# Own slot tables for every chunk's feed-forward work in a fused attention and feed-forward kernel

## The chip, the core and the metric

The kernel runs on one core of a Trainium2 chip. The metric is device time in microseconds (us) of one execution; the median of the runs shown counts. TensorE (PE), VectorE (DVE), ScalarE (ACT), GpSimd (POOL) and SyncE (SP) each work through a queue of their own in program order and meet at semaphores.

## The reference

The input is 2 sequences of 1024 tokens with 128 features. One transformer layer with the norm behind each half is computed in float32:

```
q, k, v = split(x @ w_qkv)                  # 16 heads of 8
q, k = rope(rmsnorm(q)), rope(rmsnorm(k))
a = softmax(q @ k.T / sqrt(8)) @ v
x1 = layernorm(x + a @ w_proj + b_proj)
h = silu(w1 x1) * (w2 x1)                   # 512 hidden features, each product with a scale per row
h = gelu(h1 h);  h = gelu(h2 h)
out = layernorm(x1 + w3 h)
```

## The kernel before

**Chunks and steps.** The 2048 tokens go in four chunks of 512 queries. A chunk has 32 steps: 4 groups of 4 heads, by 8 tiles of 128 keys. A step `s` is, on PE, two pairs of logits matmuls, here called L`s`a and L`s`b (each two heads, contraction over 32 rows, written to one of three PSUM tiles of two banks); on ACT, two exponentials over 128x1024, `s`a and `s`b, one for each pair, into one of four buffers of `probs`; and on PE the values V`s` (four heads into one bank, line 600), which need both exponentials. V`s` stands one step late, behind L`s+1`. A pair's PSUM tile is free again when the exponential three pairs earlier is done; two swaps in `TILE_SWAPS` turn this round-robin. The first exponential of step `s` also waits until V`s-4` has read its buffer.

**Feed-forward work between the steps.** While chunk `c` does its attention, the PE queue also holds the feed-forward work of chunk `c-1`, put between steps by tables of slots. Through one shared PSUM bank (`MIX_BANK`) go, in this order: the projection (`project`), the transposition of x1 (`x_transpose`), eight up-projections U0 to U7 of two matmuls (`up`), four pieces H0 to H3 of the first hidden layer (`hidden`, eight matmuls each, line 646), up to four pieces S0 to S3 of the second hidden layer, and, of the chunk before that, the down-projection (`down`) and the last transposition (`y_transpose`). Since they share the bank, each waits in `mix` until DVE has read out the one before (`mix_free`). DVE follows with its own `ffn_at` at the same slots: evictions, gates (`gate`, three operations), splits into a high and a low part (`gelu_split`, `second_gelu_split`), the layer norms. ACT puts a gate's tanh behind the steps in `GATE_STEPS`, and at step 20 one session of four GELUs (from chunk 2 on two more, wider ones) between two table loads. A second-layer piece that has no slot in its own chunk is carried into the next (one, into chunk 3), in two halves, at slots 1 and 3. POOL computes the reciprocal roots for the layer norms and stores the finished rows; its queue waits in line 527 until a store has landed.

**Put-off values.** At a step in `HELD_STEPS` no values are done; the next step that isn't held does all that are due. V17 to V20 are so put off to step 21, which lies beside ACT's GELU session.

**Slots.** Before, a step has two slots: `2s` behind both pairs of logits, `2s+1` behind the values. One slot, 44, is handled apart: its piece (S1) goes between L22a and L22b. All chunks use one set of tables.

After chunk 3 follows a last stage (`last_chunk`), in which nothing is left of attention, and the feed-forward work of the last chunk and the rest of the one before run to the end.

Of the kernel before, what the change touches and what calls it, by code (L numbers as in the profile page):

```python
# [31 lines left out]
HM = HID // P  # L32
# [8 lines left out]
C_S1, C_S2, C_H1, C_H2, C_W3 = 0, 4, 8, 12, 16  # L41
# [23 lines left out]

UP_SLOTS = (14, 16, 18, 20, 22, 24, 27, 28)
GATE_STEPS = (8, 10, 12, 15)
GATE_SLOTS = (21, 26, 32, 32)  # L70
# [67 lines left out]
def build(nc, x_t, x_n, w_qkv, cols, bias, w_proj, w1, w2, h1, h2, w3, tables, means, eye, out):  # L138
    ctx = ExitStack()
    with ctx:  # L140
# [407 lines left out]
        def _(pe):  # L548
# [108 lines left out]
            def y_transpose(base, c):  # L657
# [3 lines left out]
                    mm = pe.transpose(bank[:, i * P:(i + 1) * P], yT[:, i * P:(i + 1) * P], ident[:])  # L661
                mm.then_inc(mix_ready, 1)

            def ffn_at(base, c, slot, passes):

                b = c - 1
                if slot in CARRIED_SLOTS and carried(c):
                    first = CARRIED_SLOTS.index(slot) * HM // 2
                    hidden(base, b - 1, 1, HM - 1, passes, range(first, first + HM // 2))
                if slot == PROJ_SLOT:  # L670
# [3 lines left out]
                if slot in UP_SLOTS:
                    up(base, b, UP_SLOTS.index(slot), passes)
                if slot in HIDDEN_SLOTS:
                    hidden(base, b, 0, HIDDEN_SLOTS.index(slot), passes)
                if slot in SECOND_SLOTS[:second_pieces(c)]:
                    hidden(base, b, 1, SECOND_SLOTS.index(slot), passes)
                if slot == DOWN_SLOT and b:  # L680
# [296 lines left out]
        def _(act):  # L977
# [152 lines left out]
            m = HM - 1  # L1130
# [15 lines left out]
        def _(dve):  # L1146
# [403 lines left out]
            cb = 0  # L1550
# [152 lines left out]
```

## Time and profile before

| what | value |
|---|---|
| median of 3 runs | 360.25 us (359.99 to 360.4) |
| span of the profiled execution | 359.1 us; 1.15 us less than the median of the runs |
| busy in the span | PE 330.4, ACT 302.6, DVE 215.2, POOL 30.2 us |
| chunks 0, 1, 2, 3 start their exponentials near | 16.1, 89.5, 163.7, 238.4 us |
| last stage | from 314.7 to 359.1 us |

The span runs from the first to the last instruction. The profiled execution gives only its span; no device time was read for it. Busy time counts an engine's instructions, and a PE matmul's end is modelled, so matmuls that overlap are best read by the start of one and the start of the next. "Idle before" an instruction is what its engine stood still, with the engine that ended it.

### The profile page before, as it was taken

To read this page: it belongs to the slowest core of one execution; us is meant where nothing else is said; L and a number is where in the kernel's file an instruction comes from. 1 tells how busy PE (TensorE), PEld (TensorE's weight loads), DVE (VectorE), ACT (ScalarE), POOL (GpSimd) and SP (SyncE) were. 2 spreads that over 40 slices of the span, in tenths; PEclk is the share of its full clock that TensorE was granted. 3 is DMA by queue.
4 is the path that set the end of the run, shared out by engine and by line. 5 is a ranking of instruction groups with operands and counts; after the bars stand their busy time and mean duration, and the time that the engine had idled before them with its cause. 6 is when DMAs were issued, how large, how long until landed. Compare 5 with 4: busy or idle time off the path is not lost.

```text
span 359.1 us, 5700 instructions
## 1 busy us (share of the span) xinstructions
PE 330.4 (92%) x2093; PEld 134.0 (37%) x2093; DVE 215.2 (60%) x449; ACT 302.6 (84%) x360; POOL 30.2 (8%) x48
## 2 busy tenths in 40 slices
PE   7999999998999999998999999999999998999990
PEld 3432222222322354332223444333323542357780
DVE  2998988776547716304367457154577283378863
ACT  2799999899999887889999798888998889866431
POOL 5032211103100000000100000021000000120011
PEclk9999999999999999999999999999999999999997
DMA  7929936336303210203030300212113000010002
GB/s 221 311 74 316 270 131 218 119 105 235 104 8 98 66 42 2 76 29 106 0 106 0 107 0 22 84 58 78 48 58 87 19 0 3 0 32 0 0 2 64
DMA packets 14848, 29.59 MB, mean 82 GB/s; under 512 B 2704, under 2 KB 7200, under 8 KB 14816
## 3 DMA queue, kind: packets, MB, share of 16 engines
q1 hardware_dynamic: 11104, 17.02, 15.9%
q0 software_dynamic: 3280, 11.82, 9.1%
q8 instruction: 20, 0.33, 0.4%
q10 hardware_dynamic: 432, 0.33, 0.4%
q14 instruction: 12, 0.10, 0.1%
HBM read 17.65 MB, written 9.44 MB: 75 GB/s over the span
## 4 chain that ended last, share of the span: by engine, by line
PE 60%; ACT 18%; DVE 12%; issue 6%; DMA 1%; ACTq 0%; POOLq 0%; POOL 0%; DVEq 0%
PE ps L600 20%; ACT probs L1044 15%; PE ps L646 11%; PE ps L586 10%; PE ps L803 4%; PE ps L637 4%; DVE g_lo L1288 3%; PE ps L550 2%; DVE ffn L1313 2%; DVE g_hi L1287 2%; DMA mean<-in_means 1%; PE ps L871 1%; PE ps L762 1%; ACT L1054 1%; PE ps L617 1%
## 5 line engine op out<-in xcount | busy, mean ns | idle before, releaser
L1044 ACT ACTIVATE probs<-ps 128x1024 f32<-128x1024 f32 x256 | 242.3, 1040 | 23.4 <-PE ps L586 22.6
L600 PE MATMUL ps<-probs,va 128*9 128x512 f32 x896 | 112.9, 594 | 5.5 <-ACT probs L1044 4.8
L586 PE MATMUL ps<-qa,ka 32*128 32x512 f32 x512 | 72.4, 494 | 3.1 <-ACT probs L1044 2.7
L586 PEld LDWEIGHTS ps<-qa,ka 32*128 32x128 f32 x512 | 29.4, 181 | 92.6 <-ACT probs L1044 50.9
L646 PE MATMUL ps<-g_hi,w_hi 128*128 128x512 f32 x88 | 37.5, 426 | 4.4 <-DVE ffn L1313 2.4
L646 PE MATMUL ps<-g_lo,w_hi 128*128 128x512 f32 x88 | 34.7, 394 | 0.0
L600 PEld LDWEIGHTS ps<-probs,va 128*9 128x9 f32 x896 | 15.4, 89 | 50.5 <-ACT probs L1044 25.9
L1313 DVE TENSOR_SCALAR ffn<-ps,col 128x512 f32<-128x512 f32 x24 | 18.0, 750 | 25.8 <-PE ps L646 21.9
L646 PEld LDWEIGHTS ps<-g_hi,w_hi 128*128 128x128 f32 x88 | 16.5, 187 | 20.3 <-issue 8.3
L519 POOL TENSOR_TENSOR rs<-ve,mhalf 128x4 f32<-128x4 f32 x5 | 5.1, 1019 | 219.8 <-DVE ve L1276 219.8
L1250 DVE STREAM_TRANSPOSE o_tok<-ps 128x512 f32<-128x512 f32 x15 | 10.7, 715 | 18.7 <-PE ps L600 18.7
L646 PEld LDWEIGHTS ps<-g_lo,w_hi 128*128 128x128 f32 x88 | 16.6, 188 | 2.5
L600 PE MATMUL ps<-probs,v_all 128*9 128x512 f32 x128 | 16.5, 594 | 0.8 <-ACT probs L1044 0.8
L1288 DVE TENSOR_TENSOR g_lo<-ffn,g_hi 128x512 fp32r<-128x512 f32 x24 | 16.6, 693 | 0.8
L1310 DVE SCALAR_TENSOR_TENSOR ffn<-ps,col,ffn 128x512 f32<-128x512 f32 x12 | 9.0, 751 | 12.0 <-PE ps L637 12.0
L1323 DVE TENSOR_SCALAR h_raw<-ps,col 128x512 f32<-128x512 f32 x10 | 7.5, 750 | 14.3 <-PE ps L646 14.3
L550 PE MATMUL ps<-xT,wq 128*128 128x512 f32 x28 | 15.1, 633 | 0.1
L637 PE MATMUL ps<-x_hi,w_hi 128*128 128x512 f32 x24 | 11.9, 495 | 2.1 <-DVE ffn L1313 1.2
L1167 DVE SCALAR_TENSOR_TENSOR ffn<-ps,col,rope 128x512 f32<-128x512 f32 x13 | 9.7, 749 | 6.4 <-ACT ffn L1028 3.4
L1121 ACT ACTIVATE ffn<-ps,col 128x512 f32<-128x512 f32 x7 | 4.5, 690 | 10.0 <-PE ps L803 10.0
L1287 DVE CAST g_hi<-ffn 128x512 fp32r<-128x512 f32 x24 | 10.2, 424 | 2.3 <-ACT ffn L1054 1.9
L803 PE MATMUL ps<-g_lo,w_hi 128*128 128x512 f32 x32 | 10.7, 401 | 0.0
(181 smaller groups left out, 370.6 us busy)
## 6 DMA issues: line engine op xcount, KB each, us to landing
ka<-k_scr SPq DMA_DIRECT2D x56, 128.0 KB, 2.7
k_scr<-parts POOLq DMA_DIRECT2D x8, 512.0 KB, 4.0
q_scr<-parts POOLq DMA_DIRECT2D x8, 512.0 KB, 4.5
qa<-q_scr SPq DMA_DIRECT2D x56, 64.0 KB, 2.2
va<-v_all SPq DMA_DIRECT2D x14, 144.0 KB, 2.1
ffn<-in_h POOLq DMA_DIRECT2D x1, 1024.0 KB, 9.7
h_raw<-in_h POOLq DMA_DIRECT2D x1, 1024.0 KB, 8.9
xT<-in_x_t SPq DMA_DIRECT2D x3, 256.0 KB, 6.6
```

The costliest lines, as they stand in the source:

```text
L550: return pe.matmul(bank, wq[:, W_AT[i]:W_AT[i] + P], xT[:, t * CH:(t + 1) * CH], start=True, stop=True)
L586: mm = pe.matmul(s_tile(u)[:, i, :], ka[rows, slot, kt * P:(kt + 1) * P], qa[rows, slot, :], start=True, stop=not shifted)
L600: mm = pe.matmul(ps[32 * h:32 * h + VW, O_BANK, :], v, probs[:, step % 4, h, :], start=(kt == 0), stop=(kt == KT - 1))
L637: mm = pe.matmul(bank, a, x, start=(j == 0), stop=(j == len(todo) - 1))
L646: mm = pe.matmul(bank, w, x, start=(k == 0 and i == 0), stop=(k == HM - 1 and i == len(todo) - 1))
L803: mm = pe.matmul(ps[:, bank0 + m, :], a, last_tile(layer, k)[part], start=(k == 0 and part == 0 and i == 0), stop=(k == HM - 1 and part == ...
L1044: nc.scalar.activation(probs[:, step % 4, 2 * pair:2 * pair + 2, :], s_tile(u), ACT.Exp).then_inc(exp_done, 1)
L1167: return nc.vector.scalar_tensor_tensor(out=dst, in0=bank, scalar=col[:, at[of % 2]:at[of % 2] + 1], in1=table[:, half:half + CH], op0=ALU ...
L1250: nc.vector.transpose(o_tok[:, g % 2, :], ps[:, O_BANK, :]).then_inc(o_copied, 1)
L1287: link(nc.vector.tensor_copy(hi, src), cb)
L1288: return nc.vector.tensor_tensor(lo, src, hi.bitcast(F32), ALU.subtract)
L1313: ins = nc.vector.tensor_scalar(a, mix_bank, col[:, c0 + m:c0 + m + 1], None, ALU.mult)
```

## The change

Every table is now looked up by chunk (`of_chunk` takes the entry with the highest key that isn't above the chunk). A step has three slots: `3s` between the two pairs of logits, `3s+1` behind both, `3s+2` behind the values. A piece has two slots, one for each half; equal slots mean that it is done in one part. The numbers in the tables are new, for the work on PE, DVE and ACT alike.

```
-UP_SLOTS = (14, 16, 18, 20, 22, 24, 27, 28)
-GATE_STEPS = (8, 10, 12, 15)
...
-CARRIED_SLOTS = (1, 3)
...
+UP_SLOTS = {1: (22, 25, 28, 31, 34, 37, 40, 44), 2: (22, 25, 28, 31, 34, 37, 41, 44)}
+GATE_STEPS = {1: (8, 11, 12, 15), 2: (8, 10, 12, 15)}
+GATE_SLOTS = {1: (28, 41, 44, 49), 2: (31, 39, 41, 46), 3: (33, 39, 45, 47)}
+HIDDEN_SLOTS = {1: ((50, 52), (57, 57), (60, 60), (63, 63)), 2: ((50, 50), (56, 56), (60, 60), (61, 61)), 3: ((50, 52), (56, 56), (60, 60), (61, 61))}
+SPLIT_SLOTS = {1: (64, 64, 64, 65), 2: (62, 63, 64, 64), 3: (64, 64, 64, 64)}
+SECOND_SLOTS = {1: ((65, 65), (69, 69), (76, 76), (85, 86)), 2: ((65, 65), (68, 68), (77, 77), (81, 81)), 3: ((65, 65), (67, 67), (78, 80), (88, 91))}
...
+CARRIED_SLOTS = {3: ((4, 4),)}
...
+X_SLOT = {1: 16}
...
+Y_SLOT = {2: 91}
+HELD_STEPS = {1: (2, 14, 18, 19, 20, 22, 23, 25, 28), 2: (2, 14, 18, 19, 20, 22, 25, 28, 30), 3: (2, 14, 18, 19, 20, 22, 28)}
...
-HELD_STEPS = (2, 14, 18, 19, 20, 22, 25, 28)
...
+def of_chunk(table, c):
+
+    return table[max(k for k in table if k <= c)]
...
+            def pieces_at(base, c, b, layer, tiles, slots, slot, passes):
+
+                for m, at in zip(tiles, slots):
+                    if slot in at:
+                        first = at.index(slot) * HM // 2
+                        hidden(base, b, layer, m, passes, range(first, HM if at[0] == at[1] else first + HM // 2))
...
                     logits(c, step, 0, shifted)
-                    if 2 * step == BETWEEN_SLOT:
-                        ffn_at(base, c, 2 * step, passes)
+                    ffn_at(base, c, 3 * step, passes)
                     logits(c, step, 1, shifted)
-                    if 2 * step != BETWEEN_SLOT:
-                        ffn_at(base, c, 2 * step, passes)
-                    if step and step not in HELD_STEPS:
+                    ffn_at(base, c, 3 * step + 1, passes)
+                    if step and step not in of_chunk(HELD_STEPS, c):
                         for done in range(given, step):
                             values(c, done)
                         given = step
                     elif not step:
                         values(c - 1, STEPS - 1)
-                    ffn_at(base, c, 2 * step + 1, passes)
+                    ffn_at(base, c, 3 * step + 2, passes)
```

Read out into the PE queue, the change comes to this. In all three chunks the x1 transposition goes from step 6 to step 5. Chunk 1: U6 goes ahead of V12; H0 is cut in two, its second half behind L17 and ahead of V16; H1, H2 and H3 go between the pairs of steps 19, 20 and 21 (before: behind steps 18, 19 and 20); S1 goes between L23a and L23b (before: L22a and L22b); V21 to V23 all stand in step 24 (before: V21 and V22 in step 23). Chunk 2: H2 goes between L20a and L20b (before: behind step 19), S1 behind L22b, y_transpose from step 29 behind L30b, V29 and V30 together to step 31. Chunk 3: H0, H2 and S1 likewise, the carried piece in one part ahead of V0, V24 in step 25 and V25 in step 26 (before both in step 26), y_transpose behind L30b. On DVE, chunk 1's first gate now stands ahead of U3's eviction (before: behind it), its second behind U6's eviction (before: ahead of it); chunk 2's third gate stands ahead of U7's eviction (before: behind it). On ACT only chunk 1's second tanh moves, from step 10 to step 11. No instruction is added or removed.

**First place: PE, chunk 1, steps 4 to 7.** The rows are the matmuls of logits (`qa,ka`), values (`probs,va`), the transposition of x1 (`ident,rope`) and U0 (`x_hi,w_hi`). Before:

```order
L586 MATMUL ps<-qa,ka 128x512 x4
L600 MATMUL ps<-probs,va 9x512 x4
L586 MATMUL ps<-qa,ka 128x512 x4
L600 MATMUL ps<-probs,va 9x512 x4
L586 MATMUL ps<-qa,ka 128x512 x4
L624 MATMUL ps<-ident,rope 128x128 x4
L600 MATMUL ps<-probs,va 9x512 x4
L586 MATMUL ps<-qa,ka 128x512 x4
L637 MATMUL ps<-x_hi,w_hi 128x512
```

The same place of the changed kernel:

```order
L595 MATMUL ps<-qa,ka 128x512 x4
L609 MATMUL ps<-probs,va 9x512 x4
L595 MATMUL ps<-qa,ka 128x512 x4
L633 MATMUL ps<-ident,rope 128x128 x4
L609 MATMUL ps<-probs,va 9x512 x4
L595 MATMUL ps<-qa,ka 128x512 x4
L609 MATMUL ps<-probs,va 9x512 x4
L595 MATMUL ps<-qa,ka 128x512 x4
L646 MATMUL ps<-x_hi,w_hi 128x512
```

The transposition now has a whole step of logits and values between itself and U0.

**Second place: PE, chunk 2, steps 22 and 23.** The eight rows of `g_hi` and `g_lo` in the middle are S1, the row ahead of the first logits is the end of S0, `x2` is one pair of logits. Before:

```order
L646 MATMUL ps<-g_lo,w_hi 128x512
L586 MATMUL ps<-qa,ka 128x512 x2
L646 MATMUL ps<-g_hi,w_hi 128x512
L646 MATMUL ps<-g_lo,w_hi 128x512
L646 MATMUL ps<-g_hi,w_hi 128x512
L646 MATMUL ps<-g_lo,w_hi 128x512
L646 MATMUL ps<-g_hi,w_hi 128x512
L646 MATMUL ps<-g_lo,w_hi 128x512
L646 MATMUL ps<-g_hi,w_hi 128x512
L646 MATMUL ps<-g_lo,w_hi 128x512
L586 MATMUL ps<-qa,ka 128x512 x6
L600 MATMUL ps<-probs,va 9x512 x8
```

The same place of the changed kernel:

```order
L655 MATMUL ps<-g_lo,w_hi 128x512
L595 MATMUL ps<-qa,ka 128x512 x4
L655 MATMUL ps<-g_hi,w_hi 128x512
L655 MATMUL ps<-g_lo,w_hi 128x512
L655 MATMUL ps<-g_hi,w_hi 128x512
L655 MATMUL ps<-g_lo,w_hi 128x512
L655 MATMUL ps<-g_hi,w_hi 128x512
L655 MATMUL ps<-g_lo,w_hi 128x512
L655 MATMUL ps<-g_hi,w_hi 128x512
L655 MATMUL ps<-g_lo,w_hi 128x512
L595 MATMUL ps<-qa,ka 128x512 x4
L609 MATMUL ps<-probs,va 9x512 x8
```

L22b has moved from behind S1 to ahead of it.

**Third place: PE, the start of chunk 3.** The first row is V31 of chunk 2 behind L0, the rows of `g_hi` and `g_lo` are the carried piece, the last row is L2. Before:

```order
L600 MATMUL ps<-probs,va 9x512 x4
L646 MATMUL ps<-g_hi,w_hi 128x512
L646 MATMUL ps<-g_lo,w_hi 128x512
L646 MATMUL ps<-g_hi,w_hi 128x512
L646 MATMUL ps<-g_lo,w_hi 128x512
L586 MATMUL ps<-qa,ka 128x512 x4
L600 MATMUL ps<-probs,va 9x512 x4
L646 MATMUL ps<-g_hi,w_hi 128x512
L646 MATMUL ps<-g_lo,w_hi 128x512
L646 MATMUL ps<-g_hi,w_hi 128x512
L646 MATMUL ps<-g_lo,w_hi 128x512
L586 MATMUL ps<-qa,ka 128x512 x4
```

The same place of the changed kernel:

```order
L609 MATMUL ps<-probs,va 9x512 x4
L595 MATMUL ps<-qa,ka 128x512 x4
L655 MATMUL ps<-g_hi,w_hi 128x512
L655 MATMUL ps<-g_lo,w_hi 128x512
L655 MATMUL ps<-g_hi,w_hi 128x512
L655 MATMUL ps<-g_lo,w_hi 128x512
L655 MATMUL ps<-g_hi,w_hi 128x512
L655 MATMUL ps<-g_lo,w_hi 128x512
L655 MATMUL ps<-g_hi,w_hi 128x512
L655 MATMUL ps<-g_lo,w_hi 128x512
L609 MATMUL ps<-probs,va 9x512 x4
L595 MATMUL ps<-qa,ka 128x512 x4
```

L1 now stands ahead of the whole piece, and V0 behind it.

## Rows read from the trace of the kernel before

**Rows 1.** Page, part 1: busy us (share of the span) and instructions.
```profile
PE 330.4 (92%) x2093; PEld 134.0 (37%) x2093; DVE 215.2 (60%) x449; ACT 302.6 (84%) x360; POOL 30.2 (8%) x48
```

**Rows 2.** Stretch (chunk 1, steps 8-15): us, busy PE, PEld, DVE, ACT, POOL; PEclk, DMA.
```profile
104.90:121.60 16.70, 16.25 (x114) 4.70 (x118) 11.87 (x19) 16.70 (x20) 0.00 (x0) 1.00 0.20 58
```

**Rows 3.** Waits over chunks 1 to 3: who for whom, us, times, longest.
```profile
ACT probs L1044 <- PE ps L586: 20.3, 29, 1.9
```

**Rows 4.** Timeline, PE, step 10 of chunk 1: start us, us, instruction.
```profile
108.50 0.51 PE L586 MATMUL ps<-qa,ka 32*128 32x512 f32 x4
...
108.94 0.50 PE L637 MATMUL ps<-x_hi,w_hi 128*128 128x512 f32 x1
...
109.61 1.05 PE L600 MATMUL ps<-probs,va 128*9 128x512 f32 x8
...
110.58 0.51 PE L586 MATMUL ps<-qa,ka 32*128 32x512 f32 x4
```

**Rows 5.** Timeline, PE: three pairs of logits together, and one alone.
```profile
143.97 0.73 PE L586 MATMUL ps<-qa,ka 32*128 32x512 f32 x6
...
301.16 0.50 PE L586 MATMUL ps<-qa,ka 32*128 32x512 f32 x2 [0.41 <-ACT probs L1044]
```

**Rows 6.** Chain of waits, chunk 1: H1, H2, and the end of S0.
```profile
126.50 2.08 PE ps L646 x8
...
129.41 2.14 PE ps L646 x8
...
140.33 0.75 PE ps L646 x2
```

**Rows 7.** Timeline, ACT, chunk 1, steps 17 to 24: exponentials, idle before.
```profile
124.92 3.77 ACT L1044 ACTIVATE probs<-ps 128x1024 f32<-128x1024 f32 x4 [1.33 <-PE ps L586]
...
132.02 1.94 ACT L1044 ACTIVATE probs<-ps 128x1024 f32<-128x1024 f32 x2 [1.04 <-PE ps L586]
...
138.78 1.94 ACT L1044 ACTIVATE probs<-ps 128x1024 f32<-128x1024 f32 x2
141.54 1.03 ACT L1044 ACTIVATE probs<-ps 128x1024 f32<-128x1024 f32 x1 [0.82 <-PE ps L586]
144.51 2.86 ACT L1044 ACTIVATE probs<-ps 128x1024 f32<-128x1024 f32 x3 [1.95 <-PE ps L586]
```

**Rows 8.** Timeline, chunk 1, steps 5 to 8: x1, its transposition, U0, exponential 8a.
```profile
97.56 1.11 DVE L1281 TENSOR_SCALAR rope<-r,mv,rs 128x128 f32<-128x128 f32 x4 [1.17 <-POOL rs L519]
...
100.44 0.66 PE L624 MATMUL ps<-ident,rope 128*128 128x128 f32 x4
...
102.75 0.47 PE L637 MATMUL ps<-x_hi,w_hi 128*128 128x512 f32 x1 [0.24 <-DVEq L1303]
...
104.90 1.94 ACT L1044 ACTIVATE probs<-ps 128x1024 f32<-128x1024 f32 x2 [0.42 <-PE ps L586]
```

**Rows 9.** Chain of waits, chunk 3: first half of the carried piece, the projection.
```profile
239.67 1.12 PE ps L646 x4
...
244.25 1.16 PE ps L617 x8
```

**Rows 10.** Timeline, DVE, chunk 1: first gate's start, the eviction behind it.
```profile
110.62 0.69 DVE L1340 SCALAR_TENSOR_TENSOR ffn<-ffn 128x512 f32<-128x512 f32 x1 [0.15 <-DVE ffn L1310]
...
112.42 0.75 DVE L1313 TENSOR_SCALAR ffn<-ps,col 128x512 f32<-128x512 f32 x1
```

**Rows 11.** Timeline, ACT, chunk 2: exponentials from 20a, from 22b, from 30a.
```profile
206.22 1.94 ACT L1044 ACTIVATE probs<-ps 128x1024 f32<-128x1024 f32 x2 [1.04 <-PE ps L586]
...
218.69 6.52 ACT L1044 ACTIVATE probs<-ps 128x1024 f32<-128x1024 f32 x7 [0.97 <-PE ps L586]
...
234.80 5.61 ACT L1044 ACTIVATE probs<-ps 128x1024 f32<-128x1024 f32 x6 [0.92 <-PE ps L586]
```

**Rows 12.** Timeline, POOL, around the start of chunk 3: store, next reciprocal root.
```profile
239.62 0.82 POOL L525 DMA_DIRECT2D out_y<-rope  x1 [1.94 <-DVE rope L1281]
247.75 1.03 POOL L519 TENSOR_TENSOR rs<-ve,mhalf 128x4 f32<-128x4 f32 x1 [7.31 <-DVE ve L1276]
```

More of the change, by code:

```diff
@@ L121, in carried @@
 def carried(c):
-    return c >= 2 and second_pieces(c - 1) < HM
+    return range(second_pieces(c - 1), HM) if c >= 2 else range(0)
 def mix_uses(c):
-    return 2 + 2 * HM + HM + second_pieces(c) + carried(c) + (2 if c >= 2 else 0)
+    return 2 + 2 * HM + HM + second_pieces(c) + len(carried(c)) + (2 if c >= 2 else 0)
 def wait(eng, sem, count):
@@ L662, in y_transpose @@
                 mm.then_inc(mix_ready, 1)
+            def pieces_at(base, c, b, layer, tiles, slots, slot, passes):
[3 more added lines that the diff above has]
+                        hidden(base, b, layer, m, passes, range(first, HM if at[0] == at[1] else first + HM // 2))
             def ffn_at(base, c, slot, passes):
                 b = c - 1
[L667 to L670, printed above, removed]
+                if len(carried(c)):
+                    pieces_at(base, c, b - 1, 1, carried(c), of_chunk(CARRIED_SLOTS, c), slot, passes)
+                if slot == of_chunk(PROJ_SLOT, c):
                     project(base, b)
-                if slot == X_SLOT:
+                if slot == of_chunk(X_SLOT, c):
                     x_transpose(base, b)
[L674 to L680, printed above, removed]
+                if slot in of_chunk(UP_SLOTS, c):
+                    up(base, b, of_chunk(UP_SLOTS, c).index(slot), passes)
+                pieces_at(base, c, b, 0, range(HM), of_chunk(HIDDEN_SLOTS, c), slot, passes)
+                pieces_at(base, c, b, 1, range(second_pieces(c)), of_chunk(SECOND_SLOTS, c), slot, passes)
+                if b and slot == of_chunk(DOWN_SLOT, c):
                     down(base, b - 1, passes)
-                if slot == Y_SLOT and b:
+                if b and slot == of_chunk(Y_SLOT, c):
                     y_transpose(base, b - 1)
@@ L1079, in chunk @@
                         exp(c, 2 * step + pair)
-                    if step in GATE_STEPS:
-                        gate(c - 1, GATE_STEPS.index(step))
-                    if step == SESSION_STEP:
+                    if step in of_chunk(GATE_STEPS, c):
+                        gate(c - 1, of_chunk(GATE_STEPS, c).index(step))
+                    if step == of_chunk(SESSION_STEP, c):
                         for m in range(HM):
@@ L1364, in ffn_at @@
                 b = c - 1
-                if slot == CARRIED_SLOTS[-1] and carried(c):
-                    second_pre_activation(base, b - 1, HM - 1)
-                if slot == PROJ_SLOT:
+                if len(carried(c)):
+                    for m, at in zip(carried(c), of_chunk(CARRIED_SLOTS, c)):
+                        if slot == at[1]:
+                            second_pre_activation(base, b - 1, m)
+                if slot == of_chunk(PROJ_SLOT, c):
                     residual(base, cb, b)
-                if slot == X_SLOT:
+                if slot == of_chunk(X_SLOT, c):
@@ L1379, in ffn_at @@
                 for m in range(HM):
-                    if slot == SPLIT_SLOTS[m]:
+                    if slot == of_chunk(SPLIT_SLOTS, c)[m]:
                         gelu_split(cb, b, m)
-                if slot in SECOND_SLOTS[:second_pieces(c)]:
-                    second_pre_activation(base, b, SECOND_SLOTS.index(slot))
+                for m, at in zip(range(second_pieces(c)), of_chunk(SECOND_SLOTS, c)):
+                    if slot == at[1]:
+                        second_pre_activation(base, b, m)
@@ L1384, in ffn_at @@
                 for m in range(HM):
-                    if slot == SECOND_SPLIT_SLOTS[m] and b:
+                    if b and slot == of_chunk(SECOND_SPLIT_SLOTS, c)[m]:
                         second_gelu_split(cb, b - 1, m)
-                if slot == DOWN_SLOT and b:
+                if b and slot == of_chunk(DOWN_SLOT, c):
                     scale_y(base, b - 1)
-                if slot == Y_SLOT and b:
+                if b and slot == of_chunk(Y_SLOT, c):
                     finish(base, cb, b - 1)
@@ L1505, in chunk @@
                     g, kt = divmod(step, KT)
-                    ffn_at(base, cb, c, 2 * step)
+                    ffn_at(base, cb, c, 3 * step)
+                    ffn_at(base, cb, c, 3 * step + 1)
                     if kt == 0 and g:
@@ L1511, in chunk @@
                         turn_attention(c - 1, cb)
-                    ffn_at(base, cb, c, 2 * step + 1)
+                    ffn_at(base, cb, c, 3 * step + 2)
                 assert use[0] - begun == mix_uses(c)
```

24 lines of the change are left out of this document (10 added, 14 removed).

## The prediction

> **What bounds the kernel now.** I read the page's busy times first [rows 1]: PE 92%, ACT 84%, so neither alone fills the span. Then the stretches of one chunk. In the up-projections ACT is busy for all of 16.70 us and PE for 16.25, at a granted clock of 1.00, so there is nothing to win there [rows 2]. Then who waits for whom over chunks 1 to 3: ACT waits 20.3 us for logits, 29 times, at most 1.9 [rows 3]. That is the room of any change of order: PE has enough work, but some of it stands ahead of logits that ACT is waiting for. Then the timeline where those waits are: steps 16 to 24 (idle 1.33, 1.04, 0.82, 1.95 before four exponentials) [rows 7], the same places and step 30 of chunk 2 [rows 11], step 8 [rows 8]. Since neither a matmul nor an activation is added, the change is worth what it takes from these waits, less what it makes.
>
> Durations for the walk, from start to start. Four logits 0.44, an up-projection 0.67, values of a step 0.97, together 2.08 [rows 4]. A hidden piece 2.08; between H1's end (128.58) and H2's start (129.41) PE stands 0.83 but for the logits that fit in, since DVE must read the bank out [rows 6]; counted from the logits that follow a piece this hole is 0.92. Exponential b follows a by about 0.91 (six in 5.61) [rows 11]. An exponential starts 0.54 behind the start of its logits (143.97 to 144.51) [rows 5, 7]; values may start some 1.08 behind their exponential's start (its 1.03 and a semaphore).
>
> Do parted pairs cost PE time? One pair alone shows 0.50, four matmuls 0.51, six 0.73 [rows 4, 5]: two pairs side by side cost what one costs alone, also across a step's border. The new tables part six steps (19, 20, 21, 23 of chunk 1, 20 of chunks 2 and 3), the old ones three. But a parted half mostly meets a neighbour (L19b runs beside L20a), and what stays alone lies in the hole of 0.92. I count no loss. The Trainium skill (TensorEngine Tiling (Array Packing), Key Properties) says why: row tiles work independently, and a change of the tiling mode drains the engine. The rows agree on the first; by the rule alone each parted pair would be paid in full, which is a rival below.
>
> **The change part by part.**
>
> *x1's transposition a step earlier.* Before, it starts at 100.44, U0 has to wait for DVE's split until 102.75, and exponential 8a starts at 104.90 after 0.42 idle [rows 8]. x1 is complete at 97.56 + 1.11 = 98.67. Now the transposition stands ahead of V4 and starts at about 98.73; V4 waits for exponential 4b nearly as long anyway, so of the 0.66 it comes 0.3 later, and exponentials 6a and 7a some 0.1. In exchange the split is done long before U0: L7 101.84, U0 102.27, V6 102.94, L8 103.91, exponential 8a 104.46, right behind 7b. Gain 0.44 in chunk 1, all of the idle. In the other chunks x1 comes a little later against V4: I take 0.35 and 0.3. Bounds: 0 and 0.42 each. Sum **-1.1**.
>
> *Chunk 1, gates.* A gate holds DVE 1.80 (110.62 to 112.42) [rows 10]. Ahead of U3's eviction it makes U4 about 0.3 late; ACT, without slack there, passes it on at steps 11 to 13: +0.3. U7's eviction behind a gate ends over 1 us before H0 asks for the bank; the same holds in chunk 2. Bounds: 0, and 1.80 for each of the three.
>
> *Chunk 1, steps 16 to 26.* H0 in halves lets L17 in after 1.1 instead of 2.1; 17a starts 0.7 earlier (gates included), but V16 and half a piece more (a half is 1.12 [rows 9], two of them 0.16 more than one piece) stand ahead of L18. H1 between L19a and L19b gives 19a and 19b without a wait; H2 lets 20a go on time and 20b wait for L20b: 20b at 132.45 instead of 132.02 + 0.92 = 132.94. The session of GELUs is unchanged (132.94 to 138.78 = 5.84), so 21a comes at 138.29, 0.5 earlier. Behind it PE gains less: V17 to V20 and S0 stand ahead of L22, and S0's end (140.33 [rows 6]) waits for four splits on DVE, which can't start before H3's eviction; this is only 0.16 earlier, as H3 now starts behind H2 and its hole. Then L22a, L22b and L23a run together ahead of S1, so the 1.95 before 22b [rows 7] goes; S1 ends 0.16 earlier; the three values of step 24 take 2.7 in one, and 25a waits some 0.8 that it didn't before. S2 starts 1.0 earlier than before, and from there the order is the old one. Net **-1.0**, the gates included. Bounds: +0.3 and -2.8 (0.82 + 1.95).
>
> *Chunk 2.* 20a at 206.22 had waited 1.04 [rows 11]. With L19 and L20a both in the hole ahead of H2, 20a follows 19b; L20b starts where L20 did (206.22 - 0.54 = 205.68), so 20b starts at 206.21, where 207.14 was: 0.93 earlier, and so is the session. Splits, S0 and S1 gain 0.5. L22b now stands ahead of S1, in its hole (it needs exponential 21a, 213.94 + 1.08 = 215.02; the hole ends at 215.60), so 23a starts behind S1's end at 218.2, not 218.69 + 0.92 = 219.6. V23 and L24 take some back (24a waits 0.4): S2 is 1.2 earlier. At the end, L30 ahead of y_transpose (0.66, like x1's [rows 8]) takes 0.58 of the 0.92 before 30a [rows 11]; V29 and V30, put off to step 31, and the wait of L31b for 30a give part back. Net at the first exponential of chunk 3: **-1.5**. Bounds: -0.5 and -2.9, the three waits.
>
> *Chunk 3, the carried piece.* Before: half, L1, V0, half, L2, and the projection waits for the eviction until 244.25 [rows 9]. Now L1 goes first, so 1a runs behind 0b without its idle; 2a waits 1.3 for piece and V0 instead; the eviction is over when L2 is through, so the projection starts at once (0.5), and one half's extra 0.16 is saved. Walked to exponential 4a: **-1.0**. Bounds: 0 and -1.4.
>
> *Chunk 3, the rest.* H0 in halves, H2, S1 as in chunk 2 give 1.3 by step 28 (V24, done in step 25, keeps 28a on time); L30 ahead of y_transpose, without the put-off V29, 0.35 more: **-1.65** at V31. Bounds: -0.5 and -2.8. The last stage keeps its order and shifts as a whole; DVE's last layer norm in it ends just as V31 does.
>
> Sum: -1.1 - 1.0 - 1.5 - 1.0 - 1.65 = -6.25. The span 359.1 becomes about 352.9; the median of runs lies 1.15 above it, so 360.25 - 6.25 = **354.0**.
>
> **Rivals.**
>
> *Parted pairs and halves are paid, and DVE passes less on.* If neighbours didn't run side by side, three more parted steps cost 3 x 0.44 = 1.3; if S0 comes no earlier in chunks 2 and 3 because the splits are late, twice 0.5 goes, and x1's move may bring nothing in chunks 2 and 3 (0.65): 354.0 + 3.0 = 357.0. For it: ACT and PE are both full in [rows 2], so lost time is not won back. Against: the six in 0.73 [rows 5]. The Trainium skill's drain at a change of tiling mode (same page, Key Properties) would be the reason for it; the price is taken from the rows alone.
>
> *Nothing moves.* If the 20.3 us of waits [rows 3] only change place, as the new waits before 2a, 20b, 25a and 24a suggest, the sum is 0: 360.2. Against: in chunk 2 my walk finds waits of 0.2 (20b), 0.6 (23a) and 0.4 (24a) in place of three near 1.0.
>
> *Slower: POOL's queue.* y_transpose later in chunk 2 moves the store, but the head of chunk 3 gets faster: the store leaves at 239.62 and the next root, for x1, is wanted at 247.75 [rows 12], 8.1 later. Changed, the gap is about 6.4. POOL waits for the landing; if that took longer than the gap, x1 would be late, PE would stand before its transposition, now ahead of V4, and everything behind it. The kernel gets slower once the landing takes 6.4 + 6.25 = 12.7 us; at 14 the time is 361.5. The next root in the old trace waits 7.31 for DVE and not for a landing, so it lands in time there: little speaks for it.
>
> **How the numbers follow.** The forecast, 352.2 to 355.2: 0.58. The first rival and its neighbourhood, 355.2 to 359.5: 0.25. More than forecast, with waits gone that I count as staying (25a, 2a): 0.03. Nothing, within 0.2% (0.7 us, about what a measurement of this kernel can tell): 0.06. Slower, by the queue or by a place where PE stands longer than I see: 0.08. So faster 0.86, same 0.06, slower 0.08. The range goes from 352.2 to 357.3, into the first rival; its own terms bound it, as the far bounds will not all come together.
>
> **What would show it.** Right: 8a of chunk 1 without idle; 20b directly on L20b; no wait near 1.95 before 22b; a wait near 0.8 before 25a; the projection of chunk 3 without a wait; chunk 1 shorter by some 1.4, chunk 2 by 1.9, chunk 3 by 2.9, with the last stage the same length. Wrong: L22 as late as before behind S0, idle of PE in front of x1's transposition of a microsecond, a POOL wait for a landing, or matmuls of a lone pair that lengthen the stretch.

## The result and the profile after

The changed kernel takes 354.02 us in the median (353.45 to 356.67, 6 runs) against 360.32 for the kernel before (359.75 to 362.14, 6 runs, measured beside it): a ratio of 0.9835, with a 95% interval of 0.9807 to 0.9862. Two later comparisons gave 353.63 beside 359.89 (0.9827) and 354.35 beside 360.04 (0.9829). The forecast was 354.0 with a range of 352.2 to 357.3.

The page of the profiled execution (353.67 us, span 351.5), busy us and share of the span, as in [rows 1]:

```profile
PE 329.9 (94%) x2093; PEld 135.2 (38%) x2093; DVE 214.7 (61%) x449; ACT 302.9 (86%) x360; POOL 30.1 (9%) x48
```

The work is the same; the span around it is shorter. The waits of ACT over chunks 1 to 3 (us in total, times, longest), which answer [rows 3]:

```profile
ACT probs L1055 <- PE ps L595: 13.7, 26, 1.3
```

6.6 us of the 20.3 are gone, and the longest wait fell from 1.9 to 1.3. Two thirds of these waits are still there.

The trace can be cut into stretches from the start of one exponential to the start of another (0a is the first exponential of a chunk, 8a that of step 8). The head is all ahead of chunk 0, the last stage runs from the end of the last exponential to the last store that SP issues, the store from there to the end of the span. All in us:

| stretch | before | changed | changed, 3rd trace | difference (first two) | predicted |
|---|---|---|---|---|---|
| head | 16.08 | 15.20 | 15.89 | -0.88 | 0 |
| chunk 0 | 73.41 | 73.42 | 73.40 | 0.01 | 0 |
| chunk 1, 0a to 8a | 15.41 | 15.08 | 15.08 | -0.33 | -0.44 |
| chunk 1, 8a to 26a | 46.54 | 45.47 | 45.49 | -1.07 | -1.0 |
| chunk 1, 26a to the end | 12.26 | 12.27 | 12.26 | 0.01 | 0 |
| chunk 2, 0a to 8a | 15.45 | 15.22 | 15.22 | -0.23 | -0.35 |
| chunk 2, 8a to 26a | 46.45 | 45.43 | 45.48 | -1.02 | -1.2 |
| chunk 2, 26a to the end | 12.84 | 12.52 | 12.51 | -0.32 | -0.3 |
| chunk 3, 0a to 4a | 9.72 | 8.97 | 8.97 | -0.75 | -1.0 |
| chunk 3, 4a to 8a | 7.86 | 7.61 | 7.60 | -0.25 | -0.3 |
| chunk 3, 8a to 28a | 49.78 | 48.49 | 48.47 | -1.29 | -1.3 |
| chunk 3, 28a to the end | 8.89 | 8.65 | 8.64 | -0.24 | -0.35 |
| last stage | 38.61 | 38.40 | 38.47 | -0.21 | 0 |
| store | 5.77 | 4.76 | 4.96 | -1.01 | 0 |

Without head and store, which no instruction of the change touches, the differences add up to -5.7. The three traces of the changed kernel agree within 0.1 us in each stretch of the middle. The head ranges from 14.9 to 16.1 us and the store from 4.6 to 5.8 over all the traces of this study, whatever the kernel, and the trace of before has the highest value of both. So its span of 359.1 was a long one: the span fell by 7.6 us, the medians by 5.7 to 6.3.

**x1's transposition.** Timeline, PE, chunk 1 (start us, us, instruction, idle before it), which answers [rows 8]:

```profile
97.94 0.63 PE L633 MATMUL ps<-ident,rope 128*128 128x128 f32 x4 [0.20 <-DVE rope L1292]
...
101.52 0.50 PE L646 MATMUL ps<-x_hi,w_hi 128*128 128x512 f32 x1
101.86 0.40 PE L646 MATMUL ps<-x_lo,w_hi 128*128 128x512 f32 x1
```

and ACT, from exponential 3a of the same chunk on (the row of L1060 is the first tanh):

```profile
94.06 11.58 ACT L1055 ACTIVATE probs<-ps 128x1024 f32<-128x1024 f32 x12
105.52 0.63 ACT L1060 ACTIVATE ffn<-ffn 128x512 f32<-128x512 f32 x1
106.04 2.85 ACT L1055 ACTIVATE probs<-ps 128x1024 f32<-128x1024 f32 x3
```

U0 no longer waits for DVE, and the exponentials run without a break to the tanh. A new wait, 0.20 for x1, stands ahead of the transposition.

**Chunk 1, steps 17 to 26.** ACT, which answers [rows 7]:

```profile
122.91 1.94 ACT L1055 ACTIVATE probs<-ps 128x1024 f32<-128x1024 f32 x2 [0.36 <-PE ps L595]
125.43 4.69 ACT L1055 ACTIVATE probs<-ps 128x1024 f32<-128x1024 f32 x5 [0.59 <-PE ps L595]
131.10 1.02 ACT L1055 ACTIVATE probs<-ps 128x1024 f32<-128x1024 f32 x1 [0.97 <-PE ps L595]
...
136.94 1.94 ACT L1055 ACTIVATE probs<-ps 128x1024 f32<-128x1024 f32 x2
140.13 5.81 ACT L1055 ACTIVATE probs<-ps 128x1024 f32<-128x1024 f32 x6 [1.25 <-PE ps L595]
146.70 1.94 ACT L1055 ACTIVATE probs<-ps 128x1024 f32<-128x1024 f32 x2 [0.76 <-PE ps L595]
149.17 1.02 ACT L1055 ACTIVATE probs<-ps 128x1024 f32<-128x1024 f32 x1 [0.52 <-PE ps L595]
```

The first row is 17a: its wait of 1.33 is now 0.36, with 0.59 before 18a. 131.10 is 20b, straight on L20b (130.56 below, and 0.54). Six exponentials run from 22a to 24b, so the wait of 1.95 before 22b is gone; 0.76 before 25a and 1.25 before 22a are what came instead (0.82 stood before 22a). On PE, the logits that lie in the holes between H0's second half, H1, H2 and H3:

```profile
124.90 0.73 PE L595 MATMUL ps<-qa,ka 32*128 32x512 f32 x6
...
127.58 0.51 PE L595 MATMUL ps<-qa,ka 32*128 32x512 f32 x4
...
130.56 0.51 PE L595 MATMUL ps<-qa,ka 32*128 32x512 f32 x4
...
133.52 0.50 PE L595 MATMUL ps<-qa,ka 32*128 32x512 f32 x2
```

L19b runs with L20a in 0.51, L20b with L21a, and only L21b is alone. From 127.58 to 130.56 are 2.98: a piece of 2.08 and the hole of about 0.9 which DVE's read-out makes anyway.

**Chunk 2.** ACT, exponentials from 19a, 21a, 23a, 24a and 30a on, which answers [rows 11]:

```profile
200.76 4.00 ACT L1055 ACTIVATE probs<-ps 128x1024 f32<-128x1024 f32 x4 [0.31 <-PE ps L595]
...
211.48 3.78 ACT L1055 ACTIVATE probs<-ps 128x1024 f32<-128x1024 f32 x4
215.72 1.94 ACT L1055 ACTIVATE probs<-ps 128x1024 f32<-128x1024 f32 x2 [0.46 <-PE ps L595]
218.00 3.77 ACT L1055 ACTIVATE probs<-ps 128x1024 f32<-128x1024 f32 x4 [0.34 <-PE ps L595]
...
230.72 5.83 ACT L1055 ACTIVATE probs<-ps 128x1024 f32<-128x1024 f32 x6 [0.34 <-PE ps L595]
```

The wait of 1.04 before 20a is gone, as 19a to 20b now run together. Waits of 0.46 (23a), 0.34 (24a) and 0.34 (30a) stand where 0.97 and 0.92 stood.

**Chunk 3, the carried piece.** PE, from L1 to the projection, which answers [rows 9]:

```profile
235.52 0.67 PE L595 MATMUL ps<-qa,ka 32*128 32x512 f32 x4
236.11 0.50 PE L655 MATMUL ps<-g_hi,w_hi 128*128 128x512 f32 x1
...
238.17 1.05 PE L609 MATMUL ps<-probs,va 128*9 128x512 f32 x8
239.15 0.51 PE L595 MATMUL ps<-qa,ka 32*128 32x512 f32 x4
239.58 1.16 PE L626 MATMUL ps<-wp,rope 128*128 128x128 f32 x8
```

and POOL, the store and the next root, which answers [rows 12]:

```profile
236.54 0.82 POOL L534 DMA_DIRECT2D out_y<-rope  x1 [1.94 <-DVE rope L1292]
243.09 1.03 POOL L528 TENSOR_TENSOR rs<-ve,mhalf 128x4 f32<-128x4 f32 x1 [5.73 <-DVE ve L1287]
```

The projection follows L2 at once. The root comes 6.55 behind the store and waits for DVE; the store's landing holds up nothing.

### The profile page after: what moved, and what is told of

Its sections match the earlier page's. It is cut to its first block, busy times and chain, and to the rows that moved or that the text cites. A ratio compares the mean times of both kernels' runs of the same rounds, so it can differ in the third digit from the quotient of the medians.

```text
span 351.5 us, 5700 instructions
## 1 busy us (share of the span) xinstructions
PE 329.9 (94%) x2093; PEld 135.2 (38%) x2093; DVE 214.7 (61%) x449; ACT 302.9 (86%) x360; POOL 30.1 (9%) x48
## 4 chain that ended last, share of the span: by engine, by line
issue 46%; PE 33%; ACT 8%; DVE 6%; DMA 2%; POOL 1%; POOLq 0%; ACTq 0%; DVEq 0%
PE ps L609 10%; ACT probs L1055 7%; PE ps L595 5%; PE ps L814 4%; PE ps L655 4%; PE ps L559 2%; PE ps L646 1%; DMA mean<-in_means 1%; PE ps L882 1%; PE ps L773 1%; DMA out_y<-rope 1%; POOL rs L528 1%; DVE ffn L1324 1%; PE ps L571 1%; DVE rope L1292 1%
## 5 line engine op out<-in xcount | busy, mean ns | idle before, releaser
L595 PE MATMUL ps<-qa,ka 32*128 32x512 f32 x512 | 73.9, 494 | 2.7 <-ACT probs L1055 1.9
L595 PEld LDWEIGHTS ps<-qa,ka 32*128 32x128 f32 x512 | 30.3, 181 | 95.1 <-ACT probs L1055 53.0
```

What stands on the lines that cost most here:

```text
L595: mm = pe.matmul(s_tile(u)[:, i, :], ka[rows, slot, kt * P:(kt + 1) * P], qa[rows, slot, :], start=True, stop=not shifted)
```

## The experiments

Kernels named "only" have the old order, written in the new form of the tables, and one part of the new one; their diffs start from the old numbers. The others start from the changed kernel. What each did to the stretches against before (us; c1 is chunk 1, c3 8-28 runs from 8a to 28a of chunk 3, "end" from the last step named to the chunk's end):

| kernel | c1 0-8 | c1 8-26 | c2 0-8 | c2 8-26 | c2 26-end | c3 0-4 | c3 4-8 | c3 8-28 | c3 end | last |
|---|---|---|---|---|---|---|---|---|---|---|
| only_x | -0.33 | -0.09 | -0.22 | 0.04 | 0.02 | 0.01 | -0.15 | 0.10 | 0.01 | -0.04 |
| only_carry | -0.01 | -0.09 | 0.00 | 0.02 | 0.02 | -0.69 | 0.00 | 0.10 | 0.00 | 0.02 |
| only_middle | 0.01 | -1.23 | 0.00 | -1.00 | 0.01 | -0.01 | 0.00 | -1.28 | 0.18 | 0.00 |
| only_hidden | 0.01 | -0.48 | 0.00 | -0.52 | 0.02 | 0.00 | 0.01 | -0.49 | 0.01 | -0.02 |
| only_s1 | 0.01 | -0.60 | -0.01 | -0.25 | 0.01 | 0.00 | 0.00 | -0.13 | 0.00 | -0.04 |
| changed | -0.33 | -1.07 | -0.23 | -1.02 | -0.32 | -0.75 | -0.25 | -1.29 | -0.24 | -0.21 |
| old_gates | -0.32 | -1.26 | -0.24 | -0.95 | -0.32 | -0.75 | -0.26 | -1.23 | -0.25 | -0.18 |
| old_ends | -0.32 | -1.03 | -0.22 | -1.01 | -0.01 | -0.68 | -0.25 | -1.22 | 0.14 | 0.00 |
| one_set | -0.32 | -1.12 | -0.22 | -1.01 | -0.30 | -0.74 | -0.25 | 0.34 | -0.45 | 0.41 |
| ups_between | -0.01 | 1.39 | 0.00 | 1.53 | -0.30 | -0.74 | -0.03 | 1.31 | -0.28 | -0.21 |
| combined | -0.33 | -1.22 | -0.26 | -1.13 | -0.32 | -0.75 | -0.25 | -1.24 | -0.25 | -0.22 |

A stretch that a kernel leaves alone differs from before by up to 0.10 (c3 8-28 of only_x and only_carry).

Three runs divide the change into its parts, and the changed kernel runs beside them.

**only_x.** x1's transposition alone.

```
-X_SLOT = {1: 19}
+X_SLOT = {1: 16}
```

> Old order everywhere but the transposition of x1, which goes to step 5 in all three chunks. Theory: the saving is the wait before exponential 8a, less what V4 comes late; the traces of before and of the change show it as 0.33, 0.23 and 0.25 us from the first exponential of a chunk to its 8a, so about 0.8 in all: 359.5 us. Rival (nothing moves: the wait returns in the full stretch behind it): 360.3 us, and the steps 8 to 16 longer by what the head is shorter.

Measured: 359.33 beside 359.89, ratio 0.9978 (0.9962 to 0.9995). The gain is real in all three chunks, 0.33, 0.22 and 0.15, but it is 0.7 and not the 1.1 of the walk.

**only_carry.** The carried piece in one part.

```
-CARRIED_SLOTS = {3: ((2, 5),)}
+CARRIED_SLOTS = {3: ((4, 4),)}
```

> Old order everywhere but the carried piece of chunk 3, in one part ahead of V0. Theory: L1 comes a half piece earlier and the projection no longer waits for the eviction; 0.75 us by exponential 4a of chunk 3 as in the changed kernel, less when x1's transposition behind it is still late: 359.5 to 359.8 us. Rival (the whole piece ahead of V0 starves the exponentials as much as it saves): 360.3 us.

Measured: 359.14, ratio 0.9991 (0.9973 to 1.0008). The times alone can't tell it from nothing; the stretch can: 9.03 in place of 9.72, 0.69 less, where the same stretch of the kernels without this part lies within 0.02 of before.

**only_middle.** Steps 16 to 28: the tables of the hidden pieces, splits, second pieces and put-off values (chunk 2 without the 30).

```
-HELD_STEPS = {1: (2, 14, 18, 19, 20, 22, 25, 28)}
+HELD_STEPS = {1: (2, 14, 18, 19, 20, 22, 23, 25, 28), 2: (2, 14, 18, 19, 20, 22, 25, 28), 3: (2, 14, 18, 19, 20, 22, 28)}
```

`HIDDEN_SLOTS`, `SPLIT_SLOTS`, `SECOND_SLOTS` and `SECOND_SPLIT_SLOTS` have the changed kernel's numbers.

> Old order everywhere but the hidden and second-layer pieces, their splits on DVE, and the put-off values of steps 18 to 26. Theory: each chunk keeps its own saving by itself: 1.4 in chunk 1 (without the gates' 0.3), 1.0 in chunk 2, 1.3 in chunk 3, sum 3.7: 356.6 us. Rival (parted pairs of logits are paid in full): 3 x 0.44 less in chunk 1: 357.9 us.

Measured: 356.31, ratio 0.9903 (0.9887 to 0.992). The middle is the bulk: 3.5 in its three stretches, of which 0.18 goes again behind 28a of chunk 3.

**changed_again.** The changed kernel without an edit.

> The changed kernel once more, beside the others. 354.0 us by every theory. The profile shows how much of the span's 7.6 us between the two profiled executions belongs to one execution: if the stretch ahead of the first exponential is again 15.2 us and the time behind the last store again 4.4 us, it is the kernel's; otherwise it is scatter, and the order's own share is about 5.7 us.

Measured: 353.63, ratio 0.9827 (0.9811 to 0.9843). By the stretches, x1, the carried piece and the middle make 0.70, 0.69 and 3.33, together 4.7 of the 5.7; the ends of chunks 2 and 3 and the last stage (below) bring 0.9 more, and the gates take 0.2. Some 0.3 of the 5.7 is not accounted for by the parts done alone, 0.1 of it from 4a to 8a of chunk 3.

**old_ends.** y_transpose, the down-projection and V29 as before.

```
-DOWN_SLOT = {2: 86}
-Y_SLOT = {2: 91}
+DOWN_SLOT = {2: 85}
+Y_SLOT = {2: 89}
```

with the 30 taken out of chunk 2's put-off steps.

> The changed kernel, with y_transpose and the values of steps 29 to 31 in the old order in chunks 2 and 3. Theory: L30 behind V28 and y_transpose again makes 30a wait; 0.33 lost at the end of chunk 2, 0.25 to 0.4 at the end of chunk 3: 354.4 us. Rival (the head of chunk 3 waits for DVE's layer norm, which now comes earlier, and gives it back): 353.8 us.

Measured: 355.15 beside 359.8, ratio 0.9862 (0.9815 to 0.9909). Against the changed kernel's trace, 0.31 is lost at the end of chunk 2, 0.38 at the end of chunk 3 and 0.21 in the last stage. So the small gain in the last stage, which the prediction put at nothing, comes with these slots.

**old_gates.** Chunk 1's gates, its second tanh (step 10) and U6's place as before.

```
-GATE_SLOTS = {1: (28, 41, 44, 49), 2: (31, 39, 41, 46), 3: (33, 39, 45, 47)}
+GATE_SLOTS = {1: (32, 40, 49, 49), 2: (31, 39, 41, 46), 3: (33, 39, 45, 47)}
...
```

> The changed kernel, with chunk 1's up-projections, tanhs and gates in the old order (first gate behind U3's eviction, second ahead of U6's, second tanh at step 10, U6 behind V12). Theory of the prediction: the new gates cost 0.3 in chunk 1, so 0.3 less here; the middle alone already showed 1.23 instead of 1.07, so 0.15 to 0.3: 353.5 us. Rival (gates ahead of evictions hold PE up for the whole 1.80 each): 350.2 us. Second rival (U6 ahead of V12 is what helps, and is lost here): 354.2 us.

Measured: 353.74, ratio 0.9825 (0.9779 to 0.987). The new gates cost 0.2 of chunk 1 (45.28 in place of 45.47). Exponential 12a shows 0.25 of it: it starts that much later than before in the changed kernel, and on time here.

**one_set.** Chunk 1 gets chunk 2's tables but for its S3, and step 30 isn't put off; chunk 3 takes chunk 2's numbers too, with its put-off steps (25 and 30 among them).

```
-HIDDEN_SLOTS = {1: ((50, 52), (57, 57), (60, 60), (63, 63)), 2: ((50, 50), (56, 56), (60, 60), (61, 61)), 3: ((50, 52), (56, 56), (60, 60), (61, 61))}
+HIDDEN_SLOTS = {1: ((50, 50), (56, 56), (60, 60), (61, 61))}
...
```

> The changed kernel, but chunk 1 uses chunk 2's tables for up-projections, gates, hidden and second-layer pieces, splits and put-off values. Walk: H1 whole behind L18, L22b ahead of S1 and V21, V22 in step 23 give chunk 1 1.2 against the old order, its own tables 1.07: 353.6 us, no difference that the runs can show. Rival (the chunks differ enough, since only chunk 1's session lacks the two wider GELUs, that chunk 1 needs its own tables): stretch of steps 8 to 26 longer by 0.5 or more, 354.3 us or more.

Measured: 354.52, ratio 0.9835 (0.979 to 0.988). From 8a to 26a, chunk 1 is as fast with chunk 2's numbers (45.42) as with its own (45.47). Beside old_gates (45.28), whose first two gates stand as here, it is 0.14 slower, little more than the 0.10 by which untouched stretches differ; so of its own tables chunk 1 has at most that. Chunk 3 can't be read behind 26b, nor the last stage, which is 0.41 longer than before. These are stretches of its profiled execution around 26b (us, busy us and instructions of each engine, then the granted clock, DMA share, GB/s):

```profile
294.00:297.00 3.00, 2.17 (x16) 0.74 (x18) 2.27 (x5) 3.00 (x4) 0.00 (x0) 1.00 0.03 8
297.00:300.40 3.40, 3.40 (x20) 0.60 (x16) 0.00 (x0) 2.06 (x3) 0.00 (x0) 0.51 0.00 0
300.40:303.00 2.60, 2.60 (x19) 1.46 (x12) 0.00 (x0) 2.60 (x4) 0.00 (x0) 0.99 0.00 0
```

The granted clock was 0.51 for 3.4 us, the lower level of 1.2 GHz, and at 2.4 GHz before and behind it. Up to 26b chunk 3 was 0.85 ahead of before, at 27a 0.34 behind: one fall cost this execution 1.2 us. No other trace shows one there.

**ups_between.** All eight up-projections between the pairs, three gates of chunks 2 and 3 one slot earlier.

```
-UP_SLOTS = {1: (22, 25, 28, 31, 34, 37, 40, 44), 2: (22, 25, 28, 31, 34, 37, 41, 44)}
+UP_SLOTS = {1: (21, 24, 27, 30, 33, 36, 39, 42)}
...
```

> The changed kernel, with all eight up-projections of each chunk between the two pairs of logits instead of behind both (same gates and splits on DVE). Theory: in the full stretch every parted step has two lone pairs and pays 0.44 more on PE, with no hole to hide in; six steps of three chunks: 7.9 us, 361.5 us, and each stretch of steps 8 to 26 some 2.6 longer. Rival (a pair alone costs half of four, so parting is free): 353.8 us, stretches unchanged.

Measured: 362.6, ratio 1.0065 (1.0038 to 1.0092): slower than the kernel before. The three stretches from 8a are 2.46, 2.55 and 2.60 longer than in the changed kernel, as much as 0.42 for each of six parted steps, where seven lie behind 8a; the eighth, U0's, lies ahead of 8a and costs 0.2 to 0.3 there. PE in chunk 1:

```profile
104.96 0.50 PE L595 MATMUL ps<-qa,ka 32*128 32x512 f32 x2
105.40 1.05 PE L609 MATMUL ps<-probs,va 128*9 128x512 f32 x8
106.37 0.50 PE L595 MATMUL ps<-qa,ka 32*128 32x512 f32 x2
106.80 0.50 PE L646 MATMUL ps<-x_hi,w_hi 128*128 128x512 f32 x1
107.14 0.40 PE L646 MATMUL ps<-x_lo,w_hi 128*128 128x512 f32 x1
107.46 0.50 PE L595 MATMUL ps<-qa,ka 32*128 32x512 f32 x2
```

From 104.96 to 107.46 a step takes 2.50, and each lone pair 0.43 to 0.44 until the next work starts, as much as four matmuls [rows 4]. So the price in the prediction's first rival was right, and what was wrong in it was the place: the changed kernel parts pairs only where the neighbour runs along or the bank's read-out makes PE stand anyway. The Trainium skill (TensorEngine Tiling (Array Packing), Key Properties) has both halves of this, independent tiles and a drain at each change of mode; how much of the 0.43 is drain, no run here tells.

The last four runs take the middle apart and put the parts together anew, with the changed kernel beside them.

**only_hidden.** The hidden pieces and the splits alone.

```
-HIDDEN_SLOTS = {1: ((50, 50), (55, 55), (58, 58), (61, 61))}
-SPLIT_SLOTS = {1: (64, 64, 64, 65)}
+HIDDEN_SLOTS = {1: ((50, 52), (57, 57), (60, 60), (63, 63)), 2: ((50, 50), (56, 56), (60, 60), (61, 61)), 3: ((50, 52), (56, 56), (60, 60), (61, 61))}
+SPLIT_SLOTS = {1: (64, 64, 64, 65), 2: (62, 63, 64, 64), 3: (64, 64, 64, 64)}
```

> The old order, with the hidden pieces' and the splits' places alone as in the changed one (chunk 1's H2, H3 and chunk 3's H0, H1 stand between the pairs or in halves). If the middle's gain is a sum of places, each worth what it moves, this alone shortens the stretches from 8a to 26a by about 0.2 us in chunk 1, 0.5 in chunk 2 and 0.5 in chunk 3, and the time is about 358.7 us. Rival, the gain belongs to the whole chain and no part of it gives any without the rest: each stretch within 0.1 us of before, time 359.8.

Measured: 358.74 beside 360.04, ratio 0.9988 (0.9953 to 1.0023): the times alone can't tell it from nothing, but its stretches are 0.48, 0.52 and 0.49 shorter. In chunk 2, 20b and the session come 0.95 earlier, and 22b keeps 0.53 of it. ACT in chunk 1, exponentials 22a and 22b:

```profile
140.44 1.03 ACT L1055 ACTIVATE probs<-ps 128x1024 f32<-128x1024 f32 x1 [1.24 <-PE ps L595]
143.40 3.77 ACT L1055 ACTIVATE probs<-ps 128x1024 f32<-128x1024 f32 x4 [1.93 <-PE ps L595]
```

The wait of 1.95 before 22b [rows 7] stays as long as S1 stands ahead of L22b.

**only_s1.** S1 alone, behind both pairs of step 22.

```
-SECOND_SLOTS = {1: ((65, 65), (66, 66), (76, 76), (85, 85))}
+SECOND_SLOTS = {1: ((65, 65), (67, 67), (76, 76), (85, 85))}
```

> The old order, with S1 alone put behind both logits pairs of step 22 in all three chunks, so that 22b's logits stand ahead of it. By the walk of the prediction the exponential 22b then no longer waits for S1: about 0.3 us less from 8a to 26a in chunk 1 and 0.45 in chunks 2 and 3, time about 358.7 us. Rival, the matmuls of S1 only move the wait to 23a or later and nothing is won: each stretch within 0.1 us of before, 359.8.

Measured: 359.1, ratio 0.9972 (0.9952 to 0.9992); stretches 0.60, 0.25 and 0.13 shorter. Neither the walk nor the rival holds: more than the walk in chunk 1, less in chunks 2 and 3. PE in chunk 2 says why; the pairs are L22a and L22b, the row behind them S1:

```profile
214.15 0.50 PE L595 MATMUL ps<-qa,ka 32*128 32x512 f32 x2
214.90 0.50 PE L595 MATMUL ps<-qa,ka 32*128 32x512 f32 x2 [0.25 <-ACT probs L1055]
215.32 0.50 PE L655 MATMUL ps<-g_hi,w_hi 128*128 128x512 f32 x1
```

L22b waits 0.25 for exponential 21a to free its PSUM tile, and S1 stands behind it; without that wait it would start at 215.07, where the hole of 0.92 ends. With the hidden pieces' places, the session and 21a come 0.9 earlier, but S0 only 0.5, and S1 starts as the hole ends. So the two parts need each other: alone they are 0.53 and 0.17 ahead at 24a of chunk 2, together (only_middle) 0.95, about that 0.25 more. In chunk 3, another 0.3 between 26b and 27a appears only where V24 is done in step 25.

**combined.** The changed kernel with what seemed to cost taken back: chunk 1's gates as before, one table of hidden pieces, S1 behind L22b in chunk 1, its S3 in halves further apart, its put-off steps as before.

```
-HIDDEN_SLOTS = {1: ((50, 52), (57, 57), (60, 60), (63, 63)), 2: ((50, 50), (56, 56), (60, 60), (61, 61)), 3: ((50, 52), (56, 56), (60, 60), (61, 61))}
+HIDDEN_SLOTS = {1: ((50, 52), (56, 56), (60, 60), (61, 61))}
-GATE_SLOTS = {1: (28, 41, 44, 49), 2: (31, 39, 41, 46), 3: (33, 39, 45, 47)}
+GATE_SLOTS = {1: (32, 40, 49, 49), 2: (31, 39, 41, 46), 3: (33, 39, 45, 47)}
...
```

> The changed kernel with the parts taken back that cost by the runs so far: chunk 1's gates in the old slots (0.18 us less from 8a to 26a there), chunk 2's up-projections and chunk 3's hidden places for all chunks, S1 behind both pairs and S3 in halves in chunk 1, chunk 1's put-off values as before. If the places add up, about 0.5 us less than the changed kernel run beside it, 353.2 us where that takes 353.7. Rival: chunk 1's chain is held by TensorE's sum of work and not by the places, and the two kernels' stretches agree within 0.15 us.

**changed_third.** The changed kernel without an edit.

> The changed kernel as it is, for the comparison beside the combined one: 353.7 us, with the stretches as in its first two traces within 0.1 us. No theory expects otherwise; where its start and its last store come out elsewhere, that is the scatter between executions.

Measured: combined 354.77 (353.63 to 355.05), ratio 0.9841 (0.9814 to 0.9868), and changed_third 354.35 (354.02 to 354.63), ratio 0.9829 (0.9803 to 0.9854). The expected 0.5 did not come: in combined the stretches from 8a to 26a of chunks 1 and 2 are 0.17 and 0.16 shorter than in changed_third, 26a to the end of chunk 1 is 0.10 longer, and the times don't tell the two apart. No version of this study beats the changed kernel by more than its measurement can tell.

## Why the prediction was right, and where its terms were off

**The mechanism held.** The prediction said that the gain lies in the waits of ACT behind pieces in PE's queue. They fell from 20.3 to 13.7, and the places it named show it: 8a without idle, 20b on L20b, no 1.95 before 22b, a wait before 25a (0.8 predicted, 0.76 measured), the projection without a wait. In chunk 1, 21a came 0.64 earlier (predicted 0.5), 17a 0.81 (0.7); in chunk 2, 20b 0.91 (0.93), 23a 1.40 (1.4) with 24a waiting 0.34 (0.4), and 30a 0.34 where 0.92 less 0.58 was predicted. Of the lengths it named, chunk 1's is met (1.39 for 1.4, from two terms that are off in opposite directions, 0.33 for 0.44 and 1.07 for 1.0), chunk 2's and 3's aren't (1.57 for 1.9, 2.53 for 2.9).

**Nothing lost to parted pairs: right for the places of this change**, as the six logits in 0.73 and the fours in 0.51 show. It isn't right of every place: ups_between paid 0.42 a step.

**Sizes that were off.** The sum was -6.25, the stretches give -5.7.
- x1's transposition: 0.33, 0.23 and 0.25 for 0.44, 0.35 and 0.3. The walk gave chunk 1 all of the 0.42 idle before 8a, and more. V4 starts 0.34 later than before (0.3 in the walk), but it holds up the exponentials behind it by more than the 0.1 of the walk: from the first exponential of the chunk on, 6a is 0.23 late and 7b still 0.15, and 8a follows 7b at once.
- The carried piece: 0.75 for 1.0. 2a waits 1.31, as walked (1.3). In only_carry PE wins 0.77 from V31 to the projection: 0.54 at the projection (0.98 behind L2 before, 0.44 now) and 0.23 by one piece in place of two halves (2.03 for 2.26), against 0.5 and 0.16 in the walk. L3 then gives 0.08 back, which leaves the 0.69 of the stretch; nothing on PE makes up the rest of the 1.0. The other 0.06 of the changed kernel goes with the old ends (0.68).
- Chunk 2 from 8a to 26a: 1.02 for 1.2. At 24a 0.94 is there, about what the walk's 1.4 less 0.4 gives. S2 then starts 1.0 earlier and not 1.2, since L25 ahead of it takes 0.64 where the walk had 0.44 for four logits: its second pair waits 0.2 for an exponential, which has to free its PSUM tile.

```profile
218.86 0.71 PE L595 MATMUL ps<-qa,ka 32*128 32x512 f32 x4
219.50 0.49 PE L655 MATMUL ps<-g_hi,w_hi 128*128 128x512 f32 x1
```

- Chunk 3 behind 28a: 0.24 for 0.35. The old numbers of the ends cost 0.38 there, but the new middle alone makes this stretch 0.18 longer.
- The gates: 0.2 for 0.3.
- The last stage, held to keep its length: 0.2 shorter, and with the old ends it is as long as before.

That the forecast still met the median, 354.02 for 354.0, is partly luck: from 360.25, -5.7 makes 354.55, and the medians beside each other in three comparisons differ by 6.30, 6.26 and 5.69.

**The span of before.** The prediction took the median as 1.15 above the span. The changed kernel's profiled execution has 2.2 around its span (353.67 and 351.5), and so have the other executions on record (2.1 to 2.3), so that of before was likely an execution of about 361.3, longer than its median. The sum was of differences, and so it did no harm.

**The rivals.** Paid pairs: the price is as the rival had it (0.44, measured 0.42), the place was not; and its other parts failed, as L22 stands 0.47 earlier behind S0 in chunk 2 and x1's move is worth 0.23 and 0.25 in chunks 2 and 3. Nothing moves: in part; in chunk 1 0.97 before 20b, 1.25 before 22a and 0.76 before 25a and in chunk 3 1.31 before 2a are old waits in new places, 1.33 before 17a of chunk 2 is as before, and two thirds of the total stay. POOL's queue: the root waits for DVE and not for a landing.

## What to carry to other kernels

Where two engines are both nearly full, an order is worth the waits that it takes from the engine that ends last (here 6.6 us of waits gone and 5.7 us of time), and such a sum can be walked wait by wait from one trace, if the new waits are walked too. A piece of work that must stand for a shared bank makes a hole; small work of the next step belongs into it, on condition that what it needs (here a free PSUM tile) is there before the hole ends. The same split of small work costs its full price where no hole is.

## What the runs showed of the hardware

- A lone pair of logits matmuls (32 rows each) takes 0.43 to 0.44 us until the next work, as much as four; three pairs take 0.65 (124.90 to 125.55 in chunk 1 of the changed kernel, 0.73 in their own row), also across a step's border.
- One execution of fourteen traces (one_set) had TensorE's clock at 0.51 for 3.4 us amid the work. PE had been busy 2.17 of the 3.0 us before that, 3.40 of 3.40 in it, and it cost 1.2 us. The changed kernel kept the full clock in about the same place, with PE busy 2.49 of 3.00 us (below), and the kernel before from 299 to 302 with PE busy 2.24. What set the fall off, no run here shows. Executions with a mean granted clock of 0.980 to 0.989 took 1.8 to 4.5 us longer than the median of their kernel, those with 0.990 or more at most 0.9.

```profile
293.00:296.00 3.00, 2.49 (x20) 0.68 (x16) 1.26 (x3) 3.00 (x4) 0.00 (x0) 1.00 0.04 8
```

- The head of the kernel varies by 1.1 us and its last store by 1.2 us between executions of whatever order. For a change of some us, one span against another says less than stretches between the same instructions.
